# Loading two blocks of x ahead of the weights, and forming a batch's first attention scores inside its last block of projections

### Which function is being tuned?

```python
x_n   = norm(x) * g                       # layer norm, then a scale norm with factor g
u, v, base = split(silu(x_n @ uv_w.T))    # widths 512, 512, 128
q, k  = rope(base * gamma[0] + beta[0]), rope(base * gamma[1] + beta[1])
s     = relu(q @ k.T * scale + bias)**2   # 2048 x 2048 for each batch
y     = (u * (s @ v)) @ o_w.T             # gated, projected
x1    = x + norm(y + shortcut)
out   = x1 + norm(experts(norm(x1)))
```

### What does the change do?

The loads are issued in another order: blocks 0 and 1 of x and then the projection weights on the sync queue, the factor g and the small constants on ScalarE's. For block 0 GpSimd computes only the two powers, and VectorE the rest of the factors. The low part of the weights is taken in two pieces, the columns of v first, and the first projections wait for each half of their operands. In the last block of a batch, TensorE multiplies the scores of tile 0 after the group of base, ScalarE takes them after the first group of u, and VectorE takes the low parts of tiles 0 and 1 ahead of its rotation of that block. The scores of tile 1 are multiplied after the projections, as before.

```diff
@@ sync: loads
                 sp.dma_start(x_home(0), blocks(x)[0]).then_inc(x_loaded[0], 16)
-                for dst, src in small_a:
-                    sp.dma_start(dst, src).then_inc(Z["small_a"], 16)
                 sp.dma_start(x_home(1), blocks(x)[1]).then_inc(x_loaded[1], 16)
+                sp.dma_start(uv_raw[:], uv_wT.rearrange("(c p) n -> p c n", p=P)).then_inc(Z["uv_loaded"], 16)
...
@@ scalar: loads
-                act.dma_start(uv_raw[:], uv_wT.rearrange("(c p) n -> p c n", p=P)).then_inc(Z["uv_loaded"], 16)
+                act.dma_start(g_all[:], broadcast_rows(g, 1)).then_inc(Z["g_loaded"], 16)
+                for dst, src in small_a:
+                    act.dma_start(dst, src).then_inc(Z["small_a"], 16)
...
@@ gpsimd
+                def first_powers():
+                    var, step = mv1[:, 0:TB, 1], Steps(pool, Z["pool_first_step"])
+                    pool.wait_ge(Z["stats_ready"], 1)
+                    step.then(pool.tensor_scalar(first_tmp[0], var, EPS, None, ALU.add))
+                    pool.tensor_tensor(first_tmp[1], var, half[:], ALU.pow)
+                    pool.tensor_tensor(rstd1[:, 0:TB], first_tmp[0], minus_half[:],
+                                       ALU.pow).then_inc(Z["powers_ready"], 1)
...
-                pool.wait_ge(Z["small_a"], SMALL_A)
-                for n in range(NBB):
+                first_powers()
+                pool.wait_ge(Z["g_loaded"], 16)
+                for n in range(1, NBB):
                     norm_factors(n)
@@ tensor: project_block
-                    pe.wait_ge(Z["xT_hi_ready"], DC * (n + 1) + AHEAD)
-                    pe.wait_ge(Z["xT_lo_ready"], DC * (n + 1) + AHEAD)
-                    if n == 0:
-                        pe.wait_ge(Z["uv_lo"], DC)
+                    if n > 0:
+                        pe.wait_ge(Z["xT_hi_ready"], DC * (n + 1) + AHEAD)
+                        pe.wait_ge(Z["xT_lo_ready"], DC * (n + 1) + AHEAD)
                     for grp in range(N_GROUPS):
+                        if n == 0 and grp == TB:
+                            pe.wait_ge(Z["uv_lo"], 2 * DC)
...
                         for c in range(DC):
+                            if n == 0 and grp == 0:
+                                pe.wait_ge(Z["xT_hi_ready"], c + 1 + AHEAD)
+                                pe.wait_ge(Z["xT_lo_ready"], c + 1 + AHEAD)
+                                pe.wait_ge(Z["uv_lo"], c + 1)
...
+                        if grp == TB and a == NBB - 1:
+                            scores(n - a, 0, 0)
@@ tensor: attend
-                    for ib, j in KEY_TILES[:2]:
-                        scores(first, ib * BLK, j)
+                    scores(first, 0, 1)
@@ scalar: take_projections, attend
+                        if grp == TB + 1 and a == NBB - 1:
+                            if n == a:
+                                act.wait_ge(Z["consts_ready"], 2)
+                            take_scores(n // NBB, (0, 0))
...
-                        take_scores(bt, (ib, j))
+                        if (ib, j) != (0, 0):
+                            take_scores(bt, (ib, j))
@@ vector: first factors
+                def first_factors():
+                    step = Steps(dve, Z["dve_first_step"])
+                    dve.wait_ge(Z["powers_ready"], 1)
+                    step.then(dve.tensor_tensor(first_tmp[0], first_tmp[1], rstd1[:, 0:TB], ALU.mult))
+                    step.then(dve.tensor_scalar(first_tmp[0], first_tmp[0], EPS, None, ALU.max))
+                    step.then(dve.reciprocal(first_tmp[1], first_tmp[0]))
+                    step.then(dve.tensor_tensor(first_tmp[0], first_tmp[1], rstd1[:, 0:TB], ALU.mult))
+                    dve.wait_ge(Z["g_loaded"], 16)
+                    dve.tensor_scalar(norm_scale[:, 0:TB], first_tmp[0], g_all[:, 0:1], None,
+                                      ALU.mult).then_inc(Z["norm_ready"], 1)
@@ vector: split_block, attend
+                    if a == NBB - 1:
+                        split_scores(n - a, 0)
+                        split_scores(n - a, 1)
                     rotate(n, a)
...
-                        split_scores(I, j)
+                        if ib > 0 or j > 1:
+                            split_scores(I, j)
@@ vector: opening
                 block_stats(0)
                 block_stats(1)
-                split_uv(0)
+                first_factors()
                 normalise_block(0)
-                split_uv(1)
-                split_x(0, 0)
+                split_uv(0, 0)
+                split_x(0, 0, range(0, 1))
+                split_uv(1, 0)
+                split_x(0, 0, range(1, DC))
+                split_uv(0, 1)
+                split_uv(1, 1)
                 normalise_block(1)
```

More of the change, by code:

```diff
@@ L185, in gau_moe_sandwich @@
             stats2, mv2, rstd2 = sb("stats2", [P, TB, 6]), sb("mv2", [P, TB, 2]), sb("rstd2", [P, TB])
+            first_tmp = [stats2[:, :, n] for n in range(2)]
             stats_x1, mv3 = sb("stats_x1", [P, 2, 6]), sb("mv3", [P, NT, 2])
@@ L247, in gau_moe_sandwich @@
                 gated_hi biased xres_loaded stats2_ready rstd2_ready dve_ln_step pool_ln_step
-                dve_q_step dve_sum_step dve_norm_step pool_post_step pool_rows_step filled
+                dve_q_step dve_sum_step dve_norm_step dve_first_step pool_first_step powers_ready g_loaded pool_post_step pool_rows_step filled
                 rstd3_ready rows_normed half_turned half_hi half_lo logits_ready logits_kept logits_turned sigmoid_ready chosen_ready
@@ L295, in gau_moe_sandwich @@
             small_a = [
-                (ident[:], identity), (g_all[:], broadcast_rows(g, 1)),
+                (ident[:], identity),
                 (gam[:, 0:2], gamma), (bet[:, 0:2], beta),
@@ L427, in norm_factors @@
                     var, rstd, scale = mv1[:, tiles, 1], rstd1[:, tiles], norm_scale[:, tiles]
-                    step = Steps(pool, Z["pool_ln_step"], n * 7)
+                    step = Steps(pool, Z["pool_ln_step"], (n - 1) * 7)
                     pool.wait_ge(Z["stats_ready"], n + 1)
@@ L437, in norm_factors @@
                     step.then(pool.tensor_scalar(scale, norm_tmp[:, 0, :], g_all[:, 0:1], None, ALU.mult))
+                    if n == 1:
+                        pool.wait_ge(Z["norm_ready"], 1)
                     pool.sem_inc(Z["norm_ready"], 1)
+                def first_powers():
[5 more added lines that the diff above has]
+                                       ALU.pow).then_inc(Z["powers_ready"], 1)
                 def post_rstd(B, h):
@@ L1004, in _ @@
                         take_projections(first + a, a)
-                    if bt == 0:
-                        act.wait_ge(Z["consts_ready"], 2)
                     attend(bt)
@@ L1063, in normalise_block, with split_x @@
                     last.then_inc(Z["xn_ready"], 1)
-                def split_x(n, a):
+                def first_factors():
[8 more added lines that the diff above has]
+                                      ALU.mult).then_inc(Z["norm_ready"], 1)
+                def split_x(n, a, cs=range(DC)):
                     hi, lo = xT_home(a)
-                    for c in range(DC):
+                    for c in cs:
                         dve.wait_ge(Z["xT_hi_ready"], DC * n + c + 1 + AHEAD)
@@ L1140, in prepare_small, with split_uv @@
                     dve.wait_ge(Z["consts_ready"], 2)
-                def split_uv(c):
+                def split_uv(c, part):
                     dve.wait_ge(Z["uv_hi"], c + 1)
-                    dve.tensor_tensor(uv_w[1][:, c, :], uv_raw[:, c, :], uv_w[0][:, c, :].bitcast(F32),
-                                      ALU.subtract).then_inc(Z["uv_lo"], 1)
+                    for cols in ((slice(E, 2 * E),), (slice(2 * E, 2 * E + S), slice(0, E)))[part]:
+                        last = dve.tensor_tensor(uv_w[1][:, c, cols], uv_raw[:, c, cols], uv_w[0][:, c, cols].bitcast(F32),
+                                                 ALU.subtract)
+                    last.then_inc(Z["uv_lo"], 1)
                 def split_o():
```

### What did one profiled run look like?

One profiled execution on the slowest core, in us unless ns is written; L12 is line 12 of the kernel. 1 busy time (PEld: TensorE's weight loads), 2 busy tenths in 40 slices (PEclk: granted clock), 3 DMA queues, 4 the chain that ended last, 5 costly groups with the idle time before them and its releaser, 6 DMA issues. The chain is left out here.

```text
span 1186.4 us, 21724 instructions
## 1 busy us (share of the span) xinstructions
PE 1088.7 (92%) x5802; PEld 916.2 (77%) x5802; DVE 763.4 (64%) x2030; ACT 761.5 (64%) x1502; POOL 552.7 (47%) x660
## 2 busy tenths in 40 slices
PE   3999999998999999999989889599999999998586
PEld 3778888877887788888778778499999999997232
DVE  4962344655559743655455666378888888887387
ACT  3766646554657666475546466389999899998022
POOL 3300010453336006363523576457777777777254
PEclk9999999999999999999999999899999999999798
DMA  5457001022224494031322532499999899995797
GB/s 175 142 184 242 36 1 41 32 113 84 74 77 162 175 311 175 34 139 66 119 80 75 209 136 101 143 326 318 319 327 323 302 319 324 320 324 204 310 418 277
DMA packets 79616, 223.58 MB, mean 188 GB/s; under 512 B 13730, under 2 KB 35618, under 8 KB 76962
## 3 DMA queue, kind: packets, MB, share of 16 engines
q1 hardware_dynamic: 53042, 146.11, 36.5%
q0 software_dynamic: 20736, 62.94, 13.4%
q10 hardware_dynamic: 5776, 13.76, 3.1%
HBM read 143.08 MB, written 96.89 MB: 202 GB/s over the span
## 5 line engine op out<-in xcount | busy, mean ns | idle before, releaser
L1599 POOL DMA_INDIRECT y_scratch<-y_out,y_index x240 | 237.9, 991 | 103.0 <-ACT y_out L1701 53.8
L1168 DVE TENSOR_TENSOR s_pairs<-s_f,s_pairs 128x512 fp32r<-128x512 f32 x128 | 88.6, 692 | 218.3 <-ACT s_pairs L854 216.8
L25 PE MATMUL bank<-s_pairs,v_hi 128*128 128x512 f32 x512 | 206.3, 403 | 15.5 <-DVE s_pairs L1168 8.8
L470 POOL DMA_INDIRECT rows_scratch<-token_rows,row_index x168 | 171.0, 1018 | 87.2 <-issue 44.3
L27 PE MATMUL bank<-s_pairs,v_lo 128*128 128x512 f32 x512 | 202.4, 395 | 0.0
L26 PE MATMUL bank<-s_pairs,v_hi 128*128 128x512 f32 x512 | 201.3, 393 | 0.0
L848 ACT ACTIVATE s_f<-bank,last_bias 128x512 f32<-128x512 f32 x120 | 82.5, 688 | 181.0 <-PE bank L27 180.9
L25 PEld LDWEIGHTS bank<-s_pairs,v_hi 128*128 128x128 f32 x512 | 97.0, 190 | 41.4 <-issue 15.3
L25 PE MATMUL bank<-uT_hi,w_up_hi 128*128 128x384 f32 x320 | 115.6, 361 | 4.1 <-DVE w_up_lo L1741 3.4
L27 PEld LDWEIGHTS bank<-s_pairs,v_lo 128*128 128x128 f32 x512 | 96.9, 189 | 22.2
L26 PEld LDWEIGHTS bank<-s_pairs,v_hi 128*128 128x128 f32 x512 | 97.1, 190 | 19.8
(11 more groups left out here) (295 smaller groups left out, 2706.4 us busy)
## 6 DMA issues: line engine op xcount, KB each, us to landing
y_in<-y_scratch SPq DMA_DIRECT2D x16, 1536.0 KB, 20.1
first_rows<-rows_scratch SPq DMA_DIRECT2D x41, 480.0 KB
x_rows<-rows_scratch SPq DMA_DIRECT2D x40, 480.0 KB
first_w<-in_expert_w SPq DMA_DIRECT2D x41, 384.0 KB
rows_scratch<-in_fill_rows SPq DMA_DIRECT2D x32, 480.0 KB, 11.4
w_raw<-in_expert_w SPq DMA_DIRECT2D x40, 384.0 KB
u_scratch<-u_blk ACTq DMA_DIRECT2D x8, 1024.0 KB, 4.4
u_blk<-u_scratch SPq DMA_DIRECT2D x8, 1024.0 KB, 4.9
```

What stands on the lines that cost most here:

```text
L25: pe.matmul(out, w[0], x[0], start=first, stop=False)
L470: pool.indirect_dma_start(rows_dram, bass.IndirectOffsetOnAxis(ap=row_index[slot(B)][:, t, c:c + 1], axis=0), token_rows[slot(B)][:, t, :] ...
L1168: dve.tensor_tensor(s_lo[j % 2], s_f32[:, j % 2, :], s_hi[j % 2].bitcast(F32), ALU.subtract).then_inc(Z["s_lo_ready"], 1)
L1599: pool.indirect_dma_start(y_dram, bass.IndirectOffsetOnAxis(ap=y_index[k][:, t:t + 1], axis=0), y_out[k][:, t, :], None).then_inc(M[scatte ...
```

### What were the times without the change?

| what | us |
|---|---|
| median of the timed runs | 1184.8 |
| the profiled execution, its own time | 1188.21 |
| its span in the trace | 1186.4 |
| TensorE matmuls busy | 1088.7 (92%) |
| VectorE, ScalarE, GpSimd busy | 763.4, 761.5, 552.7 |
| ScalarE starts to round the weights | 7.49 |
| TensorE starts to turn block 0 | 17.26 |
| TensorE starts the first projection | 20.69 |
| values of tile 0, tile 2 begin, batch 0 | 81.38, 89.65 |
| values of tile 0, tile 2 begin, batch 1 | 401.06, 411.02 |

### What was predicted before the run?

TensorE, busy 92% of the span, was taken to set the time, through when it starts and where it waits. From 1184.8 us, less 6.8 for the opening, plus 0.8 for the handovers: 1178.8 us, range 1174.5 to 1182.3.

### Faster or slower?

About level: a run takes 0.29% less time than it did.

The change takes 1181.72 us, the median of 12 runs (1179.52 to 1183.61), where the kernel before took 1185.28 us beside it (12 runs, 1183.64 to 1186.94). The ratio is 0.9971 with a 95% interval of 0.9962 to 0.9981: 3.4 us faster, between 2.3 and 4.5.

The account below looks back on a forecast made before the run.

Parts of the forecast that it names:

- The opening gains 6.8 us: Kernel start: turning starts near 11 instead of 17.26, first projection near 13.8 instead of 20.69, removing 6.8 us.
- the landing of x: Opening: x, first in the queue ahead of 1.2 MB of weights, estimated at 4.5 us, the weights at about 10.
- the strongest way to a slower kernel: Small loads on ScalarE's queue hold back identity or x, turning gains only 1 us, rotations cost 2 more: 1187.8; slower 0.05.
- The terms behind the landing: Opening, after x: statistics 1.8 us, two powers and an addition 2.4, five small VectorE operations 0.9, normalising 1.4.
- its three terms: Opening, from turning to first projection: 1.2 us to the first turned half, 0.6 on ScalarE, 0.7 on VectorE.
- All of the opening's gain is on the path: Opening: the whole 6.8 us removed before the first projection shortens the kernel's time.
- The wait for tile 0 goes: Handover: forming tile 0 inside the last block removes TensorE's 2.56 us wait and 1.2 us of half clock.
- The wait comes back at tile 2: Batch 0 handover: rotation moves to about 81.8 to 87.6, tile 2's low half comes at 88.3, TensorE waits 2.5 us.
- The clock falls after both waits: Tile 2 of both batches: after its wait TensorE probably loses the clock again, costing 1.2 us each.
- The sum: Whole kernel: 6.8 us gained in the opening, about 0.8 lost in the two handovers, giving 1178.8 us.

### Why was the prediction right or wrong?

The main cause of the measured outcome: TensorE, which sets the time, begins its first projection 4.05 us sooner (16.64 us instead of 20.69), and the second half of the change, the earlier scores of tile 0, adds nothing, since it makes VectorE put off the rotation of q and k until tile 1's scores are there. With the new opening and the old handover the kernel took 1181.06 us, as much as with both (1181.72); with the new handover alone 1187.21 us against 1185.19; with both, and the split of tile 1 put back behind the rotation, 1174.15 us. The forecast of 1178.8 us, between 1174.5 and 1182.3, held the measured 1181.72, but its likeliest gain of 6.0 us was 1.8 times the measured 3.4: the number fell within a wide range, with one step missed.

- **The opening gains 6.8 us: wrong in size.** It gained 4.05 us in the trace, and 5.0 us (3.1 to 6.8) in the timed runs with the opening alone. The step that failed is the landing of x, estimated at 4.5 us and measured at 7.09. I had the queue's order and the bytes, but in the sum not what the other queue held: g and the identity went out on it at 0.72 and 1.20 us, beside x. (That small loads might hold x back was named as the strongest way to a slower kernel; x was held back, by 2.8 us.) With all eight of them behind the weights x landed at 4.29 us, close to the estimate, and the first projection began at 14.36, where 13.8 was forecast. The sum also left out that TensorE's turning waits for every small load: in the change the last one landed at 13.96, just before turning began at 14.09. The Trainium skill says in "DMA: Bandwidth & Descriptors", section "Queues, rings and completion order", that each DMA engine serves its queues in turn, a packet at a time; the trace agrees in that both queues moved together, with 24 packets of x to 24 of g's 4-byte ones in the half microsecond from 3.0, though 57 to 29 and 67 to 38 in those beside it. Turns alone don't explain why both together began 48 packets where one queue began 189; that stays open. The terms behind the landing were about right: from x to turning 6.5 us were forecast and 7.0 measured, from turning to projecting 2.8 (its three terms add to 2.5) and 2.55.
- **All of the opening's gain is on the path: right.** With the opening alone 3.8 us at the first projection became 4.4 us at the first attention tile, and 4.1 us of the whole time by the medians, 5.0 by the ratio. Whether a still earlier start is worth its length isn't shown: with the small loads behind the weights x came 2.8 us sooner and the first projection 2.28, but the time moved by only 0.35 us, within the noise, and in that trace more matmuls of the opening were slow, at 0.50 us or more instead of 0.39 (14 against 9). The number varies without any change of the opening too: two kernels with the same opening code, starting at 16.92 and 16.89, ran 9 and 14 slow matmuls. The Trainium skill says the same in "TensorE: Matmul & The Clock Gate", section "What's actually happening": the count of slow matmuls at a kernel's start differs from run to run. By that rule, and the traces agree, 1.0 us of difference between two single traces here (five matmuls of 0.2 us) means nothing.
- **The wait for tile 0 goes: right.** It fell from 2.56 to 0.20 us in batch 0 and from 2.54 to 0.20 in batch 1.
- **The wait comes back at tile 2, since the rotation moves behind tile 1: right, and the main reason why so large a change moved so little.** Forecast were 2.5 us of waiting in batch 0; the trace has 2.19, and 3.69 in batch 1, where two post-norms come between as well. With tile 1 split behind the rotation the waits were 0.97 and none, and the kernel was 7.6 us faster than the change, 6.9 faster than with the new opening alone, by the medians: what the earlier scores of tile 0 are worth once the rotation isn't held back. Of the 7.6 us the two traces account for 6.5: 1.2 less waiting in batch 0, 3.7 less in batch 1, and 1.6 of slow matmuls.
- **The clock falls after both waits, 1.2 us each: wrong for batch 0, too small for batch 1.** After 2.19 us of idleness the granted clock stayed at 1.00, and tile 2 of batch 0 began 1.3 us further ahead than the opening explains (6.11 against 4.80), where 0.2 was forecast. After 3.69 us it was 0.66 over the next 5 us, 1.6 us lost; with the new handover alone the same wait cost twelve slow matmuls, about 2.4 us. In the kernel before, 2.56 and 2.54 us had each been followed by slow matmuls. So these errors cancel in part, which is luck: 0.8 us lost in the two handovers was forecast, and 1.2 us (0 to 2.4) measured with the new handover alone.
- **The sum.** Opening 5.0 gained, handovers 1.2 lost, is 3.8 us; both together measured 3.4. The parts add up within their intervals, 3.1 to 6.8 and 0 to 2.4, and nothing else in the kernel has to be called on.

### What carries over to other kernels?

When an operation is moved forward in an engine's written order, look at what it waits for, not only at what waits for it: everything behind it now waits too. The split of tile 1 had no earlier input than before, so placing it ahead of 5.8 us of ready work turned 4.0 us of VectorE's idle time into a wait of the engine that sets the time. And to bring one load in early it isn't enough to issue it first in its own queue: here it landed 2.8 us sooner once the other queue was empty. Look then at what waits for the loads that were put off; here g arrived 0.6 us too late, and no gain in the time was seen.

### What was not expected of the hardware?

- Eight small loads on another queue (g's 128 packets of 4 bytes, the identity's 64 KB and six tables of at most 1 KB) delayed 512 KB by 2.8 us (x in use at 7.09 us with them beside it, at 4.29 with them behind it). While both queues were active, from 3.0 us, x moved 24 packets in half a microsecond with the DMA engines 0.16 busy; alone it moved 189.
- The granted clock in the windows reads 1.00 for the opening, while the matmuls there are 0.43 us apart, the spacing seen elsewhere at a granted clock of 0.50. In a trace's first microseconds the spacing tells the clock, not that column.
- Idle stretches of nearly the same length (2.19 and 2.20 us against 2.54 and 2.56) differed in whether slow matmuls followed: none after the first two, six to eight after the last two in the kernel before, and nine or none after the same 2.5 us in the kernel with the opening alone. Those of 3.66 to 3.71 us were followed by slow matmuls each time, eight to thirteen of them. In the change the slow ones did not come first: behind the wait of 3.69 us four matmuls ran at full clock, from 405.06 to 406.07, and then eight slow ones.
